# Routing stage of a two-layer network: bf16 operands for the rank matmuls, and another order of the groups' steps

## The diff under test

A bf16 copy is made of the one-hot rows, of the triangular matrix and of the ones, and the rank matmuls within a group read those; the running count stays float32. The order of the steps on the engines changes: `front` is split in `turn_i` and `project`; on TensorE the ranks of group 0 and of group 1 stand ahead of the projection of group 2 and of group 3; on VectorE a group's choice and places stand ahead of the next add; on GpSimd two tiles of a group are scattered ahead of the next roots and six behind them.

```diff
+        onehotb = sb("onehotb", [P, RGROUPS, RT, E], BF16)
+        onesb = sb("onesb", [P, P], BF16)
+        beforeb = sb("beforeb", [P, P], BF16)
@@ GpSimd
+            pool.memset(onesb[:, :], 1.0).then_inc(filled, 1)
             pool.memset(pad[:, 0:TOKEN], 0.0).then_inc(pad_filled, 1)
-            pool.wait_ge(filled, 6)
+            pool.wait_ge(filled, 7)
...
             roots(0)
             roots(1)
-            roots(2)
-            scatter(0, range(0, RT // 2))
-            roots(3)
-            scatter(0, range(RT // 2, RT))
-            for g in range(1, RGROUPS):
+            for g in range(2):
+                scatter(g, range(0, 2))
+                roots(g + 2)
+                scatter(g, range(2, RT))
+            for g in range(2, RGROUPS):
                 scatter(g, range(RT))
@@ ScalarE
             copy_xn(0)
+            gate_exp(0)
             copy_i(2)
-            gate_exp(0)
             copy_xn(1)
@@ TensorE
-            def front(g):
+            def turn_i(g):
                 pe.wait_ge(iT_done, g)
                 for k in range(RT):
                     mm = pe.transpose(ps_i[:, k * P:(k + 1) * P], inter[:, g * RT + k, :], ident[:, :])
                 mm.then_inc(i_turned, 1)
+
+            def project(g):
                 pe.wait_ge(added, g)
                 pe.wait_ge(iT_done, g + 1)
...
-                pe.matmul(ps_c[:, 0:RT * E], before[:, :], onehot[:, g, :, :].rearrange("p k e -> p (k e)"),
+                pe.matmul(ps_c[:, 0:RT * E], beforeb[:, :], onehotb[:, g, :, :].rearrange("p k e -> p (k e)"),
                           start=True, stop=False, skip_group_check=True)
                 for k in range(RT - 1):
                     n = RT - 1 - k
-                    pe.matmul(ps_c[:, (k + 1) * E:RT * E], ones[:, :],
-                              onehot[:, g, k, :].unsqueeze(1).to_broadcast([P, n, E]),
+                    pe.matmul(ps_c[:, (k + 1) * E:RT * E], onesb[:, :],
+                              onehotb[:, g, k, :].unsqueeze(1).to_broadcast([P, n, E]),
                               start=False, stop=True, skip_group_check=True)
...
-            front(0)
-            front(1)
+            turn_i(0)
+            project(0)
+            turn_i(1)
+            project(1)
             logits(0)
-            front(2)
+            turn_i(2)
+            ranks(0)
+            project(2)
             logits(1)
-            ranks(0)
-            front(3)
+            turn_i(3)
             ranks(1)
+            project(3)
             logits(2)
             ranks(2)
             logits(3)
@@ VectorE, in choose(g)
                 do(dve.tensor_tensor(onehot[:, g, :, :], lg[:, 3, :, :], over(4), ALU.is_ge))
+                dve.tensor_copy(onehotb[:, g, :, :], onehot[:, g, :, :])
@@ VectorE, order
+            dve.tensor_copy(beforeb[:, :], before[:, :])
...
             shift(0)
+            choose(0)
+            places(0)
             add(2)
-            choose(0)
+            normalise(2)
             shift(1)
-            normalise(2)
-            places(0)
-            add(3)
             choose(1)
             places(1)
+            add(3)
+            normalise(3)
             shift(2)
-            normalise(3)
             choose(2)
```

More of the change, by code:

```diff
@@ L1777, in ranks @@
                           start=False, stop=True, skip_group_check=True).then_inc(ranked, 1)
-            pe.wait_ge(filled, 6)
-            front(0)
-            front(1)
+            pe.wait_ge(filled, 7)
+            turn_i(0)
+            project(0)
+            turn_i(1)
+            project(1)
             logits(0)
-            front(2)
+            turn_i(2)
+            ranks(0)
+            project(2)
             logits(1)
-            ranks(0)
-            front(3)
+            turn_i(3)
             ranks(1)
+            project(3)
             logits(2)
@@ L1897, in slots @@
                 do(dve.tensor_copy(expert_of[:, :], expertf[:, :]))
-            dve.wait_ge(filled, 6)
+            dve.wait_ge(filled, 7)
             dve.tensor_copy(pad[:, TOKEN:TOKEN + 1].bitcast(I32), nowhere[:, :]).then_inc(pad_filled, 1)
             dve.tensor_copy(wide[:, :, TOKEN:TOKEN + 1].rearrange("p t a -> p (t a)").bitcast(I32), rowid[:, 0:TILES])
+            dve.tensor_copy(beforeb[:, :], before[:, :])
             dve.tensor_scalar(region[:, :], rank[:, :], -float(TILES * P), float(PAD), ALU.mult, ALU.add)
```

## The program it belongs to

```python
x = _layernorm(x + _L1_attn_ref(x, ...))          # ends with inter @ Wo + bo
# _L1_ffn_ref: E = 8 experts, D = 128, F = 512
ms = jnp.mean(x * x, axis=-1, keepdims=True)
xn = x * jax.lax.rsqrt(ms + EPS) * rms_w
logits = jnp.einsum('btd,ed->bte', xn, gate_w)
scores = jax.nn.softmax(logits, axis=-1)
top1_idx = jnp.argmax(scores, axis=-1)
top1_score = jnp.max(scores, axis=-1)
for e in range(E):
    h = jax.nn.silu(jnp.einsum('btd,df->btf', xn, W1[e]) + b1[e])
    ye = jnp.einsum('btf,fd->btd', h, W2[e]) + b2[e]
    out = jnp.where((top1_idx == e)[..., None], ye, out)
x = _layernorm(x + out * top1_score[..., None])
```

## Baseline

| | |
|---|---|
| time, median of 3 runs | 2488.61 us (2487.96 to 2489.99) |
| profiled execution, its own time | 2488.17 us |
| profiled execution, span | 2486.4 us |
| routing stage, first matmul to first gather of the experts' stage | 2238.23 to 2344.38 us |
| TensorE busy over the span | 2142.9 us (86%) |
| granted TensorE clock, whole span | 0.936 |
| granted TensorE clock, 2300 to 2329 us | 0.50 |

### One profiled run, no edit

The page is one execution under the profiler, slowest core; times in us unless marked ns, Lnnn a source line. Parts: engine busy times, 40 slices in busy tenths (PEclk is TensorE's granted clock), DMA queues, the critical chain, the costliest instruction groups (busy, mean ns, idle before and its releaser), DMA issues. The chain is left out here.

```text
span 2486.4 us, 49941 instructions
## 1 busy us (share of the span) xinstructions
PE 2142.9 (86%) x15146; PEld 1446.4 (58%) x15146; DVE 1741.1 (70%) x4280; ACT 1272.5 (51%) x2668; POOL 1057.1 (43%) x1578
## 2 busy tenths in 40 slices
PE   3999999999999999999976559999999999996486
PEld 2777878778778788787753323333333333325354
DVE  3666766666666666676646668999998999935375
ACT  1555555555555555555531105676676676771143
POOL 3766666667666666676643311000000000004586
PEclk9999999999999999999976758999999999996599
DMA  4010110110101101111011141211211211003221
GB/s 131 25 47 24 45 46 23 46 41 27 46 23 46 46 23 46 37 31 46 23 61 51 67 69 30 30 19 25 29 19 22 33 19 19 1 1 128 68 62 42
DMA packets 102920, 100.43 MB, mean 40 GB/s; under 512 B 48309, under 2 KB 89144, under 8 KB 102176
## 3 DMA queue, kind: packets, MB, share of 16 engines
q1 hardware_dynamic: 98160, 87.60, 14.2%
q0 software_dynamic: 4656, 11.49, 1.5%
HBM read 48.53 MB, written 50.46 MB: 40 GB/s over the span
## 5 line engine op out<-in xcount | busy, mean ns | idle before, releaser
L1484 DVE TENSOR_REDUCE cmax<-ps_q 128x1 f32<-128x512 f32 x1024 | 640.1, 681 | 71.5 <-PE ps_q L1372 71.2
L1336 ACT ACTIVATE pT<-ps_t 128x1024 f32<-128x1024 f32 x512 | 495.9, 1023 | 291.1 <-PE ps_t L1389 291.1
L479 ACT ACTIVATE pr<-ps_s,nmax 128x320 f32<-128x320 f32 x512 | 265.1, 523 | 415.1 <-DVE nmax L768 414.2
L1372 PE MATMUL ps_q<-ka,qa 62*128 62x512 f32 x1024 | 396.7, 494 | 53.9 <-DMA ka<-parts_dram 26.8
L1372 PEld LDWEIGHTS ps_q<-ka,qa 62*128 62x128 f32 x1024 | 165.3, 191 | 390.5 <-DVE cmax L1484 329.0
L597 POOL TENSOR_SCALAR pr<-pr,prec 128x320 f32<-128x320 f32 x512 | 314.2, 625 | 0.0
L354 PE MATMUL ps_s<-KT,qT 128*128 (+1 forms) x2048 | 307.6, 276 | 0.0
L354 PEld LDWEIGHTS ps_s<-KT,qT 128*128 128x128 f32 x2048 | 282.9, 192 | 19.5 <-issue 13.0
L1304 POOL COPY vg<-v 128x36 f32<-128x36 f32 (+1 forms) x128 | 20.8, 218 | 624.0 <-PE ps_o L1400 623.7
L557 POOL TENSOR_TENSOR spare<-spare 128x1 f32<-128x1 f32 x321 | 104.9, 327 | 418.6 <-DVE prec L773 416.0
L1400 PE MATMUL ps_o<-pT,vg 128*32 128x512 f32 x2048 | 274.3, 608 | 0.5 <-ACT pT L1336 0.3
(11 more groups left out here) (245 smaller groups left out, 3405.2 us busy)
## 6 DMA issues: line engine op xcount, KB each, us to landing
rows_dram<-blank SPq DMA_DIRECT2D x32, 1032.0 KB, 5.6
gV<-gk_dram SPq DMA_DIRECT2D x66, 128.0 KB, 2.9
parts_dram<-part SPq DMA_DIRECT2D x16, 512.0 KB, 3.0
qa<-parts_dram SPq DMA_DIRECT2D x128, 64.0 KB
ka<-parts_dram SPq DMA_DIRECT2D x128, 64.0 KB
w<-in_w SPq DMA_DIRECT2D x2, 2048.0 KB, 10.3
xT<-in_xT SPq DMA_DIRECT2D x34, 64.0 KB, 4.7
b<-in_b SPq DMA_DIRECT2D x1, 2048.0 KB, 17.3
```

What stands on the lines that cost most here:

```text
L479: e = act.activation(pr[:, p % 2, a * KEYS:(a + 1) * KEYS], ps_s[p % 2][:, a, 0:KEYS], ACT.Exp, bias=nmax[:, p % 2, a:a + 1], scale=1.0, a ...
L1336: act.activation(pT[:, step % 2, 2 * k:2 * k + 2, :], ps_t[k][:, :, :], ACT.Exp, scale=SCALE1).then_inc(t_exp, 1)
L1372: pe.matmul(ps_q[bank(s, (kind, c))][:, :], qa[r, hg, a // 2, k * P:(k + 1) * P], ka[r, hg, a // 2, h * 512:(h + 1) * 512], start=True, st ...
L1484: dve.tensor_reduce(cmax[:, a, k, h:h + 1], ps_q[bank(s, (kind, c))][:, :], AX.X, ALU.max, negate=True).then_inc(unit_read, 1)
```

## A guess before measuring

The prediction took the chain to group 3's places to bound the routing stage: four ranks shortened by 2.2 us each, less about 0.3 us for casts, the new order at zero. 2488.6 - 8.5 = 2480.1, forecast 2480.0 us, range 2476.5 to 2483.3.

## Measured

About level: a run takes 0.47% less time than it did.

| | before | changed |
|---|---|---|
| time, median of 5 runs | 2488.61 us (2487.77 to 2489.99) | 2476.77 us (2474.51 to 2477.23) |
| ratio to before | | 0.9953, interval [0.9942, 0.9964] |
| profiled execution, its own time and span | 2488.17 us, span 2486.4 us | 2477.23 us, span 2475.4 us |
| routing stage, first turn to first gather | 2238.23 to 2344.38, 106.15 us | 2240.28 to 2333.41, 93.13 us |
| first gather to the end of the span | 142.0 us | 142.0 us |

The change saves 11.8 us by the medians. In the two traces the routing stage is 13.0 us shorter, the experts' stage behind it is as long as before, and the stage began 2.05 us later in the changed kernel's profiled execution. Of that, 0.14 us is TensorE's longer wait for GpSimd's fills ahead of the first turn (1.49 us after 1.35), which now include that of the bf16 ones; the rest lies ahead of the stage.

What follows compares the result with a forecast made beforehand.

Steps and rivals of the forecast that it cites:

- the prediction's own lowest price of the ranks: VectorE's wait for a group's ranks with bf16: 1.6 us if a record takes half of 0.22 us.
- What ends the stage: End of the routing stage: a chain, not a busy engine; group 3's places, then eight scatters at 1.25 us each.
- The ranks, the step that failed: VectorE's wait for each group's ranks: from 4.26 us to 2.0 us with bf16, 2.2 us less.
- the prediction's upper bound: Wait for a group's ranks with bf16: eight single records at 0.22 us and the count's 0.67 us, 2.4 us.
- the sum had 8.5: Whole saving: 8.8 us from the ranks less about 0.3 us for VectorE's four casts, from 2488.6 to 2480.1 us.
- All four ranks on the chain: Routing stage, new order: projections of groups 2 and 3 stand behind ranks of 0 and 1; 4 x 2.2 = 8.8 us.
- The new order "at about zero": Routing stage: group 3's projection moves some 5 us back; in return `normalise(3)` no longer waits behind group 2's logits.
- VectorE's wait of 5.38 us for group 2's logits: VectorE's idle time ahead of `normalise(3)`, 5.38 us, which was to go in the new order.
- the last eight scatters still start on the places: GpSimd: scatters of groups 0 to 2 fill its gaps; its last eight still start when group 3's places are ready.
- The way to the other side: Group 3's chain: two more matmul steps and a scatter wait, bf16 saving little, about 2494 us; slower given 0.03.

## Afterwards

### Why the prediction was right, and which term was mis-sized

**The outcome.** The changed kernel was forecast at 2480.0 us, in a range of 2476.5 to 2483.3, faster. It took 2476.77 us against 2488.61: the direction was right, and the time lies in the range by 0.3 us. There was luck in that: the prediction's own lowest price of the ranks (1.6 us for a group) makes 2478.3 us, and no term of its sum accounts for the rest of the range below that. The main cause is the bf16 rank matmuls, the small matmuls that count how many earlier tokens of a group took the same expert: with them alone, in the old order, the kernel took 2478.23 us (0.9958 of before); with the new order alone, on float32 ranks, it took 2487.24 us (0.9995, interval 0.9985 to 1.0004).

**What ends the stage.** The prediction said that the routing stage ends on a chain, with group 3's places and eight scatters behind them. (Places are the row numbers that VectorE makes of the ranks; a scatter writes one tile's rows and takes GpSimd 1.27 us.) That held: the first gather follows the end of group 3's places by 16.05 us before and by 15.94 us in the changed kernel, and the places come 13.0 us sooner, counted from the start of group 2's transposes.

**The ranks, the step that failed.** Behind a group's choice VectorE waits for its rank matmuls: 4.26 us before. The prediction took 2.0 us for this wait with bf16, with 1.6 and 2.4 us as bounds; it was 1.13 us. It saw that bf16 takes one record where float32 takes two, but it priced the bf16 record at 0.22 us, that of a float32 record, or half of that. The weight loads of the last ranks (PEld) show the size, in the kernel before and then in the changed one (start, us, engine, line, x records):

```profile
2323.56 3.11 PEld L1773 LDWEIGHTS ps_c<-onehot,ones_d 128*128 128x128 f32 x14
2326.54 0.55 PEld L1776 LDWEIGHTS ps_c<-counted_d,ones_d 128*128 128x128 f32 x2
```

```profile
2315.29 0.34 PEld L1779 LDWEIGHTS ps_c<-onehotb,onesb 128*128 128x128 bf16 x7
2315.55 0.50 PEld L1782 LDWEIGHTS ps_c<-counted_d,ones_d 128*128 128x128 f32 x2
```

14 float32 loads are 2.98 us from the first start to the next line's, 0.213 us each; seven bf16 loads are 0.26 us, 37 ns each. The moving side is 8 to 64 columns wide, and the logits' matmuls of only 8 columns also go at 0.22 us a record (16 in 3.58 us), and so do the projections' of 128 columns (16 in 3.75 us at the same clock), so the moving columns don't set this pace. That the load of the 128 weight columns sets it is the likeliest reading; no run takes it apart from a fixed cost of a four-byte record. With float32r copies in the changed kernel (one record, four bytes) the eight matmuls took 1.72 us, the wait was 2.56 us and the time 2480.86 us: that is what halving the records is worth, near the prediction's upper bound. The rest of the way to 1.13 us comes with the two-byte operands. The term is therefore 4 x 3.13 = 12.5 us and not 4 x 2.2 = 8.8 us. In the traces the stage became 13.0 us shorter where the sum had 8.5: 3.7 us of this miss are the ranks, and about 1 us is the new order, put at zero. By the medians the saving is 11.8 us and the miss 3.3 us.

The granted clock was 0.50, the 1.2 GHz level, from 2300 us to the end of the ranks in both kernels. The Trainium skill, in "TensorE: Matmul & The Clock Gate", section "LDWEIGHTS (loading the stationary operand)", gives the time of a load as its columns over 1.2, in ns, which makes an estimate of 107 ns for 128 columns: one bf16 load's own duration agrees (104 and 116 ns, the means of the changed kernel's two lines), but these loads start 37 ns apart, and the float32 ones last 333 ns and start 213 ns apart. Its section "Weight-path perf modes — Fast Weight Load (FWL) and DoubleRow" says that weights of 128 columns whose type is not float32 are loaded faster, measured at about twice. The direction agrees here; the spacing of the bf16 loads, at 37 ns, is 5.8 times shorter than that of float32r records (215 ns), and the measurement decides. No run here shows which mechanism of the load it is.

**All four ranks on the chain.** The prediction counted four shortened ranks in the new order, and that was right: the places came 13.0 us sooner, which is 12.5 us, about 1 us of the new order, and about 0.1 us back for each of VectorE's four casts that make the bf16 one-hot rows. But they lie on the chain in the old order as well: bf16 alone brought the places forward by 11.7 us. The prediction's reading that VectorE waits 4.26 us for each group's ranks holds for groups 1 to 3 only. In the kernel before VectorE doesn't wait for those of group 0 (L1856, no idle time before it); TensorE does its 3.8 us of them ahead of group 3's transposes (L1743), and so they delay that group:

```profile
2276.22 0.57 PE L1769 MATMUL ps_c<-onehot,before_tail 128*128 128x64 f32 x2 [0.81 <-DVE counted_d L1851]
...
2280.01 1.91 PE L1743 MATMUL ps_i<-ident_tail,inter 128*128 128x128 f32 x8
...
2281.07 0.21 DVE L1856 TENSOR_TENSOR at<-ps_c,region 128x64 f32<-128x64 f32 x1
```

**The new order "at about zero".** Right for the order by itself (1.1 us of the stage, none that the times show), and nearly so beside bf16 (from group 2's transposes to the first gather 67.55 against 69.47 us in the traces; the times, 2476.77 and 2478.23 us, have overlapping intervals). VectorE's wait of 5.38 us for group 2's logits did go, as the prediction said, but `normalise(3)` now waits 2.06 and 0.43 us for the roots, which the prediction did not count. Within the order, though, lies a piece that isn't zero. Once the places come sooner, GpSimd's scatters, 1.27 us each, nearly fill its time: in the changed kernel 22 run without a gap behind the roots of group 3, and group 3's places arrive just as it gets to them. With GpSimd's old order alone put back there are 28 behind those roots, and the kernel took 2483.61 us, 6.8 us more. The prediction said that the last eight scatters still start on the places; in the changed kernel they do so only just, as the places are ready at 2317.47 us and the scatter ahead of them ends at 2317.50.

**The way to the other side.** A slower kernel at 2494 us, by a longer serial chain in group 3 while bf16 saves little, did not come: even with float32 ranks the new order was not slower than before.

### What to carry to other kernels

Price a chain of small matmuls by the spacing of their records, in the type that they will have, and not by moving columns: here, where zeros and ones stand on both sides, bf16 copies took eight matmuls from 3.43 us (2323.18 to 2326.61) to 0.30 us, for one cast of about 0.1 us. When a step on the chain gets shorter, look at once at the engine that the chain feeds: here the scatters of GpSimd became the second limit, and with their old order put back 6.8 us of the gain were gone. Count a change of order and a change of cost by themselves before adding them up.

### What the runs showed of the hardware

- At the granted clock of 0.50, matmuls of 128 weight columns and 8 to 64 moving columns follow each other every 37 ns in bf16 and every 215 ns in float32r; float32 takes two records of 213 ns each.
- The stage's first transposes took 1.78 us in the changed kernel's profiled execution and 1.09 us in that of the changed kernel with GpSimd's old order, which does the same work up to there; the granted clock from 2241 to 2245 us was 0.50 in the one and 0.65 in the other, and the stretch from there to group 2's transposes took 25.6 and 24.4 us. So the moment at which the clock falls at the stage's start moves between executions, and the 1.2 us between these two are as much as the new order alone is worth.
